# The attention product of a decoder layer: issued for each key slot by itself, not for two slots together

## The chip, the cores and the metric

The kernel runs on one core of a Trainium2 chip. The metric is the device time of one execution in microseconds (us). The change is to one engine's order of work; inputs, outputs and arithmetic are the same.

## What is computed

One decoder layer with post-normalization, for 8 sequences of 256 tokens and width 128 in float32: self-attention with relative positions (16 heads of width 8), cross-attention of the 256 tokens to 1601 context rows (16 heads of width 8), and a feed-forward layer of 8 experts with a router. The change is inside cross-attention:

```python
q = _split(Q @ Wq.T)
k = _split(K @ Wk.T)
v = _split(V @ Wv.T)
scores = jnp.einsum('bhsd,bhtd->bhst', q, k) / jnp.sqrt(jnp.float32(DIM_K))
attn = jax.nn.softmax(scores, axis=-1)
out = jnp.einsum('bhst,bhtd->bhsd', attn, v)
...
x = _layernorm(x + _L0_attn_ref(x, ...), axis=-1)
x = _layernorm(x + _L0_xattn_ref(x, ctx_1024, ctx_1024, ...), axis=-1)
x = _layernorm(x + _L0_ffn_ref(x, ...), axis=-1)
```

## The kernel before, in words

Cross-attention is the backbone of the program. The 16 heads of a sequence are taken in 4 groups of `QH` = 4 heads (in the code a group is a quad, numbered `q`), and the 1601 context rows in `TT` = 13 blocks of 128 rows, the last of which overlaps the one ahead of it. One group of heads with one block of context rows is a **slot**: 13 slots a group, 52 a sequence, `STEPS` = 416 in all. A slot is numbered `j`, its block in the group is `t = j % TT`.

Each engine has a program of its own (L591 and behind), and all of them walk over the same slots, `for j in range(J0, J1)`. What TensorE issues in a slot (L1484 to L1500):

- `unit(a)`, `unit(c)`, `unit(d)` (L1281): up to three matrices of scores, tokens by 512 context rows, in one of two PSUM banks (`b_mx`). VectorE reduces each to a maximum per token (`reduce`, L1061, L1069). They are made `LEAD` = 22 slots ahead of the slot that needs the maximum. A group has `UQ` = 26 of them, and tables (`FIRST_CHUNKS` L244, `CHUNKS`) and for the last sequence a rule over `shares` (L233) set how many stand in each slot.
- `scores(n)` and `scores(m)` (L1304): the scores of slot `j + 1`, transposed (context rows by tokens), two heads in each, in one of three PSUM banks (`b_sc`). The maximum is subtracted inside the matmul by extra rows. ScalarE turns each into exponentials in one of 6 SBUF buffers `pr` (`probs`, L902, L914). The scores number `n` wait until exponential `n - 3` has been made.
- the jobs `one` and `two`: all else, moved into the slots by tables of positions (`WHEN`, `FIRST`): the self-attention of the next sequence (`qe`, `sc`, `pt`, `pv`), projections, transposes, the router.
- `attend(j)` (L1321): the attention product of slot `j`, values times exponentials, which this change is about.

`attend` gives each of the 4 heads a matmul with 9 output rows (8 of values and one of ones, for the sum of the softmax), 256 columns, in float32. The four heads write into four quadrants of one bank `b_o`, at partitions 0, 32, 64 and 96, and accumulate over the 13 slots of the group. In the trace a float32 matmul like this is two records, so a slot's product is 8 records. When the 13 slots are done, ScalarE copies the bank (`keep_quad`, L916, L918), and the next group's first product waits for that copy.

The lines that wait and signal in `attend`:

```python
if t == 0:
    wait_past(pe, s_oc, q)          # the copy of the group before
...
pe.wait_ge(s_ex, 2 * j + 2)         # both exponentials of slot j
for k in range(QH):
    n = 2 * j + k // 2
    last = mm(quadrant(b_o, k), vb[:, b % 2, t, g * QH + k, :],
              pr[:, n % NPR, k % 2 * S:(k % 2 + 1) * S], start=t == 0, stop=t == TT - 1, shared=True)
last.then_inc(s_pv, 1)
```

Before the change slot 0 of a group issues no product; slot 1 issues those of slots 0 and 1, slot 3 those of 2 and 3, and so on to slot 11, and slot 12 issues its own.

Of the kernel before, what the change touches and what calls it, by code (L numbers as in the profile page):

```python
# [7 lines left out]
def decoder_layer(nc, x, ctx_in, w_self, pos_emb, w_cross, w_router, w1, w2, out):  # L8
# [10 lines left out]
    H = D // HD  # L19
    R = pos_emb.shape[0] // 2  # L20
    E, _, FF = w1.shape
    ST = S // P
    TT = -(-TK // P)
# [43 lines left out]
    def in_two(j):  # L67
        return [[job[1:] for job in sorted(plan.get(2 * j + i, ()), key=lambda job: job[0])] for i in range(2)]
# [220 lines left out]
    with ctx:  # L289
# [235 lines left out]
        def wait_kept(eng, name, b, arg=0):  # L525

            k, u = place_of[(name, b, arg)]
            eng.wait_ge(s_kept[k], u + 1)
# [8 lines left out]
        def wait_past(eng, s, v):  # L537
            if v > 0:
                eng.wait_ge(s, v)
# [36 lines left out]
        def quadrant(bank, q):  # L576
            return bank[q * QUAD:q * QUAD + V1, 0:S]
# [6 lines left out]
        def units(j):  # L584

            n0, n1 = first_unit.get(j, (0, 0))
            return [n0 + i if n0 + i < n1 else None for i in range(3)]

        def halves(j):

            n = 2 * (j + 1)  # L591
            return (n, n + 1) if 0 <= n < 2 * STEPS else (None, None)
# [671 lines left out]
        def _(pe):  # L1264
# [13 lines left out]
            def mm(dst, lhsT, rhs, start=True, stop=True, shared=False):  # L1278
                return nc.tensor.matmul(dst, lhsT, rhs, start=start, stop=stop, skip_group_check=shared)  # L1279

            def unit(n):  # L1281
                if n is None:
                    return
                b, g, i, st, c = unit_of(n)
                bank = b_mx[n % 2]
                if n == 0:
                    pe.wait_ge(s_onesk, 16)
                if n < 2 and used[3 + n]:
                    pe.wait_ge(s_kept[3 + n], used[3 + n])
                if i == 0:  # L1290
                    pe.wait_ge(s_kl[g], 16 * NP * (b + 1))
                    pe.wait_ge(s_ql[g], 32 * (b + 1))
                wait_past(pe, s_mr, n - 1)
                if c < QH * NFC:
                    h, c0 = g * QH + c // NFC, c % NFC * CH
                    last = mm(bank[:, 0:CH], qs[:, h, st * P:(st + 1) * P], ks[:, h, c0:c0 + CH])
                else:
                    for k in range(QH):
                        h = g * QH + k
                        last = mm(bank[:, k * RST:(k + 1) * RST], qs[:, h, st * P:(st + 1) * P],  # L1300
                                  ks[:, h, NFC * CH:TK])
                last.then_inc(s_mw, 1)

            def scores(n):  # L1304
                if n is None:
                    return
                q, t = n // (2 * TT), n // 2 % TT
                b, g = q // NQ, q % NQ
                if t == 0 and n % 2 == 0:
                    pe.wait_ge(s_ml[g], 16 * NP * (b + 1))  # L1310
                if n < 3 and used[n]:
                    pe.wait_ge(s_kept[n], used[n])

                wait_past(pe, s_ex, n - 2)
                t0 = t * P if t < TT - 1 else LAST0
                for k in range(2):
                    h = g * QH + n % 2 * 2 + k
                    last = mm(b_sc[n % 3][:, k * S:(k + 1) * S], ks[:, h, t0:t0 + P], qs[:, h, :])
                last.then_inc(s_sw, 1)

            def attend(j):  # L1321
                if not 0 <= j < STEPS:
                    return
                q, t = j // TT, j % TT
                b, g = q // NQ, q % NQ
                if t == 0:

                    wait_past(pe, s_oc, q)
                    for c in (2, 3):
                        wait_kept(pe, "vp", b, c)  # L1330
                pe.wait_ge(s_ex, 2 * j + 2)
# [5 lines that stand above are left out]
# [145 lines left out]
            for j in range(J0, J1):  # L1482
                one, two = in_two(j)
                a, c, d = units(j)  # L1484
                n, m = halves(j)
                unit(a)
                scores(n)
                for each in one:
                    job(*each)
                unit(c)  # L1490
                scores(m)
                for each in two:
                    job(*each)
                unit(d)

                t = j % TT
                if t % 2:
                    attend(j - 1)
                if t % 2 or t == TT - 1:
                    attend(j)  # L1500

            def transposes(e):
                pe.wait_ge(s_ei[e], 16 * NR)
# [62 lines left out]
```

## Time and profile before

| | |
|---|---|
| median of 3 runs | 1044.71 us |
| lowest and highest | 1042.21 and 1048.0 us |
| the profiled execution's own time | 1044.44 us |
| its span in the profile | 1042.70 us |
| TensorE busy | 931.3 us, 89% of the span |
| VectorE busy | 753.7 us, 72% |
| ScalarE busy | 672.3 us, 64% |
| GpSimd busy | 378.2 us, 36% |

The profile is of one execution. PE is TensorE's matmuls, PEld its weight loads, which run beside them, DVE is VectorE, ACT ScalarE, POOL GpSimd. A matmul's recorded duration contains its latency, so that a row of many overlaps with the next; what a matmul costs in a stream is the distance from its start to the next start. Idle time in brackets is that of the row's engine just before it, with what released it. The slots run from about 153 us to 956 us of the span. Ahead of them stand the first sequence's projections and self-attention, behind them the experts.

### The profile page before, as it was taken

The page shows a single profiled execution, that of the slowest core. Times are in us where ns is not written, and L with a number is a line of the kernel's source. Part 1 is how long each engine was busy: PE and PEld are TensorE (multiplying, and loading weights), DVE is VectorE, ACT ScalarE, POOL GpSimd, SP SyncE. Part 2 cuts the span into 40 slices and gives each one's busy share as a digit, 9 for nine tenths or more (in the row PEclk, how much of TensorE's full clock was granted, in tenths as well). Part 3 has the DMA queues.
Part 4 walks back from the last instruction along what each step waited for, and adds up shares of the span by engine and source line. Part 5 has one row for each costly group of instructions (what it writes and reads, how often), then busy time and mean ns, then how long its engine had stood idle before and what let it go on. Part 6 is the DMA issues. An engine that isn't in the chain of part 4 may idle for free. (4 is left out here: it accounts for less than half of the span.)

```text
span 1042.7 us, 23922 instructions
## 1 busy us (share of the span) xinstructions
PE 931.3 (89%) x8674; PEld 544.2 (52%) x8674; DVE 753.7 (72%) x1949; ACT 672.3 (64%) x1372; POOL 378.2 (36%) x542
## 2 busy tenths in 40 slices
PE   5345589999999999999999999999999999997593
PEld 4233255556655665556555655565556444443373
DVE  7333587777888787878787888788878888872263
ACT  3334247777777877787777777777777676676120
POOL 5416234342454235423542254335322200210165
PEclk9878899999999999999999999999999999999697
DMA  6965771775076516751576147613751112021230
GB/s 184 270 203 168 228 232 47 222 222 171 25 224 199 188 39 189 224 189 51 160 246 192 55 144 242 212 54 118 232 173 43 56 47 80 7 82 36 61 102 18
DMA packets 125233, 146.98 MB, mean 141 GB/s; under 512 B 10971, under 2 KB 110916, under 8 KB 122812
## 3 DMA queue, kind: packets, MB, share of 16 engines
q1 hardware_dynamic: 121803, 140.46, 42.9%
q0 software_dynamic: 1920, 4.39, 1.2%
q8 instruction: 70, 1.15, 0.5%
q10 hardware_dynamic: 1392, 0.60, 0.2%
q14 instruction: 48, 0.39, 0.1%
HBM read 91.28 MB, written 53.95 MB: 139 GB/s over the span
## 5 line engine op out<-in xcount | busy, mean ns | idle before, releaser
L1069 DVE TENSOR_REDUCE mx<-bank 128x1 f32<-128x512 f32 x768 | 504.9, 687 | 136.7 <-PE bank L1279 133.3
L914 ACT ACTIVATE pr<-bank 128x512 f32<-128x512 f32 x832 | 465.4, 601 | 172.9 <-PE bank L1279 164.5
L1279 PE MATMUL bank<-ks_raw,qs 128*128 128x512 bf16 (+1 forms) x1024 | 312.1, 338 | 19.4 <-DVE mx L1069 12.3
L1279 PE MATMUL bank<-qs,ks_raw 128*128 128x256 bf16 x1664 | 308.2, 273 | 3.8 <-ACT pr L914 2.4
L574 POOL TENSOR_TENSOR zp<-zp,smx 128x512 f32<-128x512 f32 x116 | 120.5, 1039 | 295.5 <-DVE smx L1118 295.5
L1279 PE MATMUL bank<-pr,vb 128*9 128x256 f32 x3328 | 221.6, 380 | 0.1
L1279 PEld LDWEIGHTS bank<-qs,ks_raw 128*128 128x128 bf16 x1664 | 156.0, 98 | 100.4 <-ACT pr L914 18.6
L1279 PEld LDWEIGHTS bank<-ks_raw,qs 128*128 128x128 bf16 x1024 | 89.5, 98 | 148.4 <-DVE mx L1069 91.0
L1118 DVE CUSTOM_DVE_ANT_0 zp<-bank,bias_raw 128x256 f32<-128x256 f32 x240 | 91.1, 418 | 41.7 <-DMA bias_raw<-d_rel 36.0
L1279 PEld LDWEIGHTS bank<-pr,vb 128*9 128x9 f32 x3328 | 68.9, 89 | 95.3 <-issue 37.8
L976 ACT ACTIVATE pT<-bank 128x512 f32<-128x512 f32 x128 | 76.8, 600 | 48.4 <-PE bank L1339 48.3
L1339 PE MATMUL bank<-ident,zp 128*128 128x128 f32 x480 | 76.4, 284 | 28.9 <-POOL zp L574 28.9
L972 ACT COPY qe<-bank 128x512 f32<-128x512 f32 x120 | 71.7, 598 | 18.1 <-DMA d_rel<-qe 10.9
L1339 PEld LDWEIGHTS bank<-ident,zp 128*128 128x128 f32 x480 | 58.1, 147 | 35.4 <-POOL zp L574 30.5
L1279 PE MATMUL bank<-estack,sq 128*128 128x256 bf16 x256 | 49.8, 278 | 1.6 <-DMA sq<-d_sq 1.6
L1279 PE MATMUL bank<-sk,sq 128*128 128x256 bf16 x256 | 50.3, 279 | 0.0
L1279 PE MATMUL bank<-ks_raw 128*128 128x128 f32 (+2 forms) x256 | 45.3, 331 | 1.2 <-ACT ks_raw L1012 1.2
L792 POOL TENSOR_SCALAR rs<-mv 128x2 f32<-128x2 f32 x16 | 3.6, 224 | 109.6 <-DVE mv L1052 109.6
L543 POOL CAST mp<-m 8x128 bf16<-8x128 f32 x32 | 9.3, 291 | 90.2 <-ACT m L989 90.2
L1279 PEld LDWEIGHTS bank<-ks_raw 128*128 128x128 f32 (+1 forms) x256 | 34.3, 182 | 8.7 <-issue 3.9
L543 POOL CAST kp<-k 128x400 bf16<-128x400 f32 (+1 forms) x32 | 16.6, 520 | 56.1 <-ACT k L900 55.9
L1279 PE MATMUL bank<-pT,sv 128*9 128x256 f32 x512 | 33.6, 380 | 2.7 <-issue 2.7
(189 smaller groups left out, 914.4 us busy)
## 6 DMA issues: line engine op xcount, KB each, us to landing
bias_raw<-d_rel SPq DMA_DIRECT2D x64, 512.0 KB, 4.7
d_rel<-qe SPq DMA_DIRECT2D x120, 256.0 KB, 3.6
ks_raw<-d_k SPq DMA_DIRECT2D x96, 300.8 KB
d_k<-kp SPq DMA_DIRECT2D x24, 401.0 KB, 4.9
ctxs<-in_ctx_dram SPq DMA_DIRECT2D x8, 768.0 KB, 5.3
qs<-d_q SPq DMA_DIRECT2D x32, 144.0 KB
sq<-d_sq SPq DMA_DIRECT2D x29, 144.0 KB
sk<-d_sk SPq DMA_DIRECT2D x87, 48.0 KB
```

The source lines that it names most:

```text
L543: e.tensor_copy(part(0), src).then_inc(s, 1)
L574: return eng.tensor_tensor(z, z, smx[:, h, :].unsqueeze(2).to_broadcast([P, ST, S]), ALU.subtract)
L792: nc.gpsimd.tensor_scalar(rs, mv, eps, None, ALU.add).then_inc(s_rch, 1)
L914: nc.scalar.activation(pr[:, n % NPR, :], b_sc[n % 3][:, :], ACT.Exp, scale=SCALE).then_inc(s_ex, 1)
L972: nc.scalar.copy(qe_of[b][g % 2][:, :, i, :], bank[:, :].rearrange("p (t s) -> p t s", t=ST)).then_inc(done, 1)
L976: nc.scalar.activation(pT[:, arg % QH, :], bank[:, :], ACT.Exp, scale=SCALE).then_inc(done, 1)
L1069: nc.vector.tensor_reduce(mx4[:, h, st, c % NFC:c % NFC + 1], bank[:, 0:CH], AX, ALU.max).then_inc(s_mr, 1)
L1118: last = nc.vector.tensor_tensor_reduce(out=self_scores(b, h)[:, st, :], in0=bank[:, st * S:(st + 1) * S], in1=bias[:, g % 2, st, h % QH, ...
L1279: return nc.tensor.matmul(dst, lhsT, rhs, start=start, stop=stop, skip_group_check=shared)
L1339: return nc.tensor.transpose(bank, src, ident[:])
```

## The change

After each slot's work TensorE issues that slot's product. Nothing else is edited.

```diff
@@ -1492,12 +1492,7 @@
                 for each in two:
                     job(*each)
                 unit(d)
-
-                t = j % TT
-                if t % 2:
-                    attend(j - 1)
-                if t % 2 or t == TT - 1:
-                    attend(j)
+                attend(j)
```

For slots outside 0 to 415 `attend` returns at once. The products of slots 0, 2, 4, 6, 8 and 10 of each group are issued one slot earlier than before; those of slots 1, 3, 5, 7, 9, 11 and 12 stay in the slot in which they were. ScalarE's and VectorE's orders are the same as before.

On TensorE, in the middle of the program, where the outputs of self-attention are transposed (the trace's rows at 500 us are this place). In these rows `pr,vb` is the attention product, `ks_raw,qs` with 512 columns a matrix for VectorE's maximum, `qs,ks_raw` the scores for ScalarE, `estack,sq` relative positions and `ident,sob` a transpose; an instruction of the product stands for two records of the trace. Before:

```order
L1279 MATMUL bank<-ks_raw,qs 128x512
L1279 MATMUL bank<-qs,ks_raw 128x256 x2
L1279 MATMUL bank<-estack,sq 128x256 x2
L1279 MATMUL bank<-ks_raw,qs 128x512
L1279 MATMUL bank<-qs,ks_raw 128x256 x2
L1339 MATMUL bank<-ident,sob 128x128 x4
L1279 MATMUL bank<-ks_raw,qs 128x512
L1279 MATMUL bank<-qs,ks_raw 128x256 x2
L1279 MATMUL bank<-ks_raw,qs 128x512
L1279 MATMUL bank<-pr,vb 9x256 x8
L1279 MATMUL bank<-ks_raw,qs 128x512
```

And now:

```order
L1279 MATMUL bank<-ks_raw,qs 128x512
L1279 MATMUL bank<-qs,ks_raw 128x256 x2
L1279 MATMUL bank<-estack,sq 128x256 x2
L1279 MATMUL bank<-pr,vb 9x256 x4
L1279 MATMUL bank<-ks_raw,qs 128x512
L1279 MATMUL bank<-qs,ks_raw 128x256 x2
L1339 MATMUL bank<-ident,sob 128x128 x4
L1279 MATMUL bank<-ks_raw,qs 128x512
L1279 MATMUL bank<-qs,ks_raw 128x256 x2
L1279 MATMUL bank<-ks_raw,qs 128x512
L1279 MATMUL bank<-pr,vb 9x256 x4
L1279 MATMUL bank<-ks_raw,qs 128x512
```

The block of 8 instructions has become two of 4, with a slot's other work between them.

On TensorE again, in the last sequence, at the change from one group to the next (`ident,ob` transposes the outputs of cross-attention). Before:

```order
L1279 MATMUL bank<-qs,ks_raw 128x256 x2
L1279 MATMUL bank<-pr,vb 9x256 x4
L1279 MATMUL bank<-ks_raw,qs 128x512
L1279 MATMUL bank<-qs,ks_raw 128x256 x4
L1339 MATMUL bank<-ident,ob 128x128 x4
L1279 MATMUL bank<-ks_raw,qs 128x512
L1279 MATMUL bank<-qs,ks_raw 128x256 x2
L1279 MATMUL bank<-ks_raw,qs 128x512
L1279 MATMUL bank<-qs,ks_raw 128x256 x2
L1279 MATMUL bank<-ks_raw,qs 128x512
L1279 MATMUL bank<-pr,vb 9x256 x8
```

And now:

```order
L1279 MATMUL bank<-qs,ks_raw 128x256 x2
L1279 MATMUL bank<-pr,vb 9x256 x4
L1279 MATMUL bank<-ks_raw,qs 128x512
L1279 MATMUL bank<-qs,ks_raw 128x256 x4
L1339 MATMUL bank<-ident,ob 128x128 x4
L1279 MATMUL bank<-pr,vb 9x256 x4
L1279 MATMUL bank<-ks_raw,qs 128x512
L1279 MATMUL bank<-qs,ks_raw 128x256 x2
L1279 MATMUL bank<-ks_raw,qs 128x512
L1279 MATMUL bank<-qs,ks_raw 128x256 x2
L1279 MATMUL bank<-ks_raw,qs 128x512
L1279 MATMUL bank<-pr,vb 9x256 x4
```

Slot 12's product stands alone in both. The next group's first product now comes after one slot of other work instead of two.

## Rows read from the trace of the kernel before

**Rows 1.** The page, part 1: busy time, share and instructions of each engine.

```profile
PE 931.3 (89%) x8674; PEld 544.2 (52%) x8674; DVE 753.7 (72%) x1949; ACT 672.3 (64%) x1372; POOL 378.2 (36%) x542
```

**Rows 2.** Busy time by stretch, from 280 and from 850 us.

```profile
core 0: us, PE busy (x) PEld busy (x) DVE busy (x) ACT busy (x) POOL busy (x), PEclk, DMA share, GB/s
...
280.00:755.00 475.00, 474.41 (x4664) 275.42 (x4662) 382.44 (x963) 366.93 (x754) 197.68 (x284) 1.00 0.51 162
...
850.00:950.00 100.00, 94.50 (x937) 43.96 (x933) 73.33 (x177) 70.63 (x143) 11.45 (x22) 1.00 0.17 55
```

**Rows 3.** TensorE in order of time (start, duration, operation), a pair.

```profile
501.02 0.38 PE L1279 MATMUL bank<-qs,ks_raw 128*128 128x256 bf16 x2
501.24 0.38 PE L1279 MATMUL bank<-ks_raw,qs 128*128 128x512 bf16 x1
501.55 1.05 PE L1279 MATMUL bank<-pr,vb 128*9 128x256 f32 x16
502.53 0.39 PE L1279 MATMUL bank<-ks_raw,qs 128*128 128x512 bf16 x1
```

**Rows 4.** Waits, 185 to 850 us: total, times, longest.

```profile
PE bank L1279 <- DVE mx L1069: 0.9, 2, 0.7
...
PEld bank L1279 <- DVE mx L1069: 52.7, 131, 1.0
PEld bank L1279 <- ACT pr L914: 22.5, 71, 0.5
```

**Rows 5.** The weight load behind the same pair, in order of time.

```profile
502.53 0.10 PEld L1279 LDWEIGHTS bank<-ks_raw,qs 128*128 128x128 bf16 x1 [0.43 <-DVE mx L1069]
```

**Rows 6.** TensorE in order of time, two single blocks (slot 12).

```profile
284.20 0.38 PE L1279 MATMUL bank<-ks_raw,qs 128*128 128x512 bf16 x1
284.51 0.62 PE L1279 MATMUL bank<-pr,vb 128*9 128x256 f32 x8
285.06 0.39 PE L1279 MATMUL bank<-ks_raw,qs 128*128 128x512 bf16 x1
...
336.39 0.38 PE L1279 MATMUL bank<-ks_raw,qs 128*128 128x512 bf16 x1
336.70 0.62 PE L1279 MATMUL bank<-pr,vb 128*9 128x256 f32 x8
337.25 0.61 PE L1279 MATMUL bank<-qs,ks_raw 128*128 128x256 bf16 x4
```

**Rows 7.** The product's records from 185 and from 850 us: shortest/median/longest ns, starts.

```profile
L1279 PE MATMUL bank<-pr,vb x2640: 379/379/386, 186.0 to 849.8; 128*9 128x256 f32 x189
...
L1279 PE MATMUL bank<-pr,vb x572: 379/379/386, 849.8 to 955.6; 128*9 128x256 f32 x191
```

**Rows 8.** Waits, 850 to 950 us.

```profile
PE bank L1279 <- ACT pr L914: 1.9, 7, 0.4
PE bank L1279 <- DVE mx L1069: 1.4, 5, 0.4
...
PEld bank L1279 <- DVE mx L1069: 21.1, 57, 0.7
PEld bank L1279 <- ACT pr L914: 9.3, 23, 0.7
```

**Rows 9.** TensorE, then ScalarE, in order of time, in the last slots.

```profile
933.82 1.05 PE L1279 MATMUL bank<-pr,vb 128*9 128x256 f32 x16
934.80 0.83 PE L1279 MATMUL bank<-qs,ks_raw 128*128 128x256 bf16 x6
935.88 0.39 PE L1279 MATMUL bank<-qs,ks_raw 128*128 128x256 bf16 x2 [0.25 <-ACT pr L914]
936.20 1.05 PE L1279 MATMUL bank<-pr,vb 128*9 128x256 f32 x16
...
937.62 2.06 ACT L914 ACTIVATE pr<-bank 128x512 f32<-128x512 f32 x4 [0.32 <-PE bank L1279]
```

**Rows 10.** ScalarE in order of time, near the blocks of rows 6.

```profile
283.83 0.60 ACT L914 ACTIVATE pr<-bank 128x512 f32<-128x512 f32 x1
...
337.38 0.37 ACT L918 COPY ob<-bank 128x256 f32<-128x256 f32 x1
```

## The prediction, made before the changed kernel ran

> **What bounds the kernel now.** I read the totals by engine first, then the busy time by stretch, then the waits, then the order of time. TensorE has the most busy time, 931.3 us of a span of 1042.7, against 753.7 for VectorE and 672.3 for ScalarE [rows 1]. The stretches say where this matters. From 280 to 755 us TensorE is busy for 474.41 of 475.00 us at a granted clock of 1.00 (the 2.4 GHz level), while VectorE has 382.44 and ScalarE 366.93 [rows 2]. From 850 to 950 us it is 94.50 of 100. How many of the products fall into these stretches is counted below; it is nearly all.
>
> Busy is not proof of streaming, so I look at starts. In steady work a score matrix of 512 columns starts 0.22 us after the two of 256 ahead of it [rows 3]; the same 0.21 to 0.22 us recurs all through the stretch. That is the matmuls' own pace. In the same rows an attention block is different: the matmul ahead of it started 0.31 us earlier instead of 0.22, and the next plain matmul starts 0.98 us after the block's start.
>
> The waits look as if VectorE and ScalarE held TensorE up, and this has to be read with care. Between 185 and 850 us the weight loads sat idle 52.7 us for VectorE's reductions and 22.5 us for ScalarE's exponentials, but the matmuls themselves only 0.9 us [rows 4]. The weight load runs ahead of the matmuls, and after every attention block it is idle for 0.43 us whatever released it [rows 5]: a wait put down to VectorE there hides inside the 0.98 us. It is no lost time of its own.
>
> **What the change does to the work.** Every instruction stays. ScalarE and VectorE have the same order as before, and so have the transfers. There are 32 groups of four heads with 13 slots each, 416 slots. A pair of slots (2 times 4 products, 16 records in the trace) was issued at slots 1, 3, 5, 7, 9 and 11, and one slot alone (8 records) at slot 12: 7 blocks in a group, 224 in all. Now there are 13 in a group, 416 in all: 192 more places where TensorE goes from full-width matmuls to the products with 9 output rows and back.
>
> **The price of one more block.** The trace has both forms, so nothing has to be guessed. The single block at slot 12: the matmul ahead starts 0.31 us before it, the next one 0.55 us behind its start, 0.86 in all, read alike at 284.51 and 336.70 us [rows 6]. The pair: 0.31 and 0.98, 1.29 in all [rows 3]. The second half of a pair thus costs 1.29 - 0.86 = 0.43 us, and the single block costs its 0.43 too plus the plain matmul's own 0.22 ahead of it, which leaves 0.86 - 0.43 - 0.22 = 0.21 us for going there and back. Two singles with their two matmuls ahead take 1.72 us, a pair with its own and one more plain matmul 1.29 + 0.22 = 1.51 us, again 0.21 apart. 192 blocks at 0.21 us are **40.3 us**. The bounds: 0.12 us, if only the part behind the block (0.55 - 0.43) grew, gives 23.0; 0.22, by the other rounding of these rows, gives 42.2. I take 0.21, because the singles are the very thing that the change makes more of, and the one at 284.51 stands behind a plain score matmul, as most of the new ones will.
>
> The Trainium skill, page "TensorEngine Tiling (Array Packing)", section "Key Properties", says that changing the tiling mode, not just the tile, drains TensorE. The 9-row products go to four 32-partition quadrants, the matmuls around them use the full array, so by that rule each further block pays a drain; this speaks against the change, and the trace agrees, with the 0.31 and 0.55 us of the sentences above.
>
> Where these 192 fall: of the product's 3328 records (416 times 8), 2640 start between 185 and 850 us and 572 behind that [rows 7]. So some 152 new blocks (32 us) lie in the saturated stretch, 33 (7 us) behind it and 7 ahead of it.
>
> **What comes back.** Work on the other engines now starves less in bursts: a pair kept the score banks from being refilled for about a microsecond. That is no gain in itself, since neither is the bound. It becomes one only where TensorE in turn waited for them. The rows bound it. Below: the matmuls' own idle time, 0.9 us from 185 to 850, and 1.9 + 1.4 = 3.3 from 850 to 950 [rows 4, 8], 4.2 together. Above: the weight loads' idle time for VectorE and ScalarE less the 0.43 us behind each block. That is 75.2 us less some 150 times 0.43, leaving 10.7, and 30.4 us less some 31 times 0.43, leaving 17.1 [rows 4, 8], 27.8 together; the blocks counted here are my estimate from the counts of idle times (202 and 80) and of blocks (some 178 and 35). One piece can be worked out. In the last 20 slots there are no reductions, only scores and products: two slots take 936.20 - 933.82 = 2.38 us, in which three score matmul groups follow the pair at once and the fourth starts 1.08 - 0.65 = 0.43 us late for ScalarE, which then has 2.06 us of exponentials and 0.32 us of idle time [rows 9]. Two slots with single blocks would be 2 times (0.22 + 0.31 + 0.55) = 2.16 us, above ScalarE's 2.06, so they may run at 2.16: against a base raised by 0.21 to 2.59 that gives back 0.43 us ten times, 4.3. Of the other stalls I take 2 us between 850 and 922 and 3 from the long stretch, in all 9.3. That is nearer to the lower bound because weight loads come some 0.1 to 0.2 us ahead of their matmul, so that part of each idle time is hidden, and because slots with three reductions close together remain: the numbers of reductions in each slot are tables and rules that the change leaves as they are, made for light and heavy slots in turn.
>
> **What might be late next.** Two waits move. The product of an even slot now comes a slot earlier and waits for that slot's exponentials. Before the single block at 284.51 us, in just this position, the last exponential had started at 283.83 and took 0.60 [rows 10]: it ended 0.08 us ahead of the block, and the block still started 0.31 us behind its predecessor. Behind the waiting product stand TensorE's next reductions' and scores' matmuls, so a late exponential would hold all. I cost it at nothing, with 0.08 us of cover as its weak point. Second, a group's first product now waits for ScalarE's copy of the group before (0.37 us) at the end of slot 0, not of slot 1. At 31 group changes this wait has at least 0.55 us and two score groups ahead of it. The tightest, of which the order has six, is that of 336.70 us [rows 6]: there the first product could start after 0.55 + 0.45 + 0.09 = 1.09 us, at 337.79, and the copy, from 337.38, ended at 337.75 [rows 10]. With some delay to hand it on I price these six at 0.1 us each, 0.5 in all, and the others at nothing. For the bound I take a late start as it stands in the last slots, 0.43 us for ScalarE [rows 9]: at all 31 changes it would be 13 us. Queues: the loads of keys and queries wait for whole groups of 13 products, whose last one stays in its place; SP and POOL see nothing new. PSUM and SBUF buffers come free earlier or at the same point, never later.
>
> **The sum.** The profiled execution took 1044.44 us, with a span of 1042.70; the median of the runs is 1044.71, so both bases are the same to 0.3 us. 1044.4 + 40.3 - 9.3 + 0.5 = 1075.9, told as **1076 us**, 3% slower.
>
> **The rivals.**
> *Full price and new waits.* TensorE's stalls stay, since they come from three reductions in a row, and some group changes or exponentials are late. For it: the 0.08 us of cover [rows 10]. Against it: the single blocks of today show no late start. From 1044.4 + 40.3 = 1085 to 1044.4 + 40.3 + 13 = 1098. Chance 0.22.
> *Larger give-back.* The even spread removes most of what the weight loads waited for: 1044.4 + 40.3 - 27.8 = 1057, or much the same with the 0.12 us price and the forecast's give-back (1044.4 + 23 - 9 = 1058). For it: in the last 100 us reductions and exponentials are the two chief causes of idle weight loads [rows 8]. Against it: 0.9 us of matmul idle in 665 us [rows 4]. Chance 0.15.
> *No price, so not slower.* What surrounds a block might grow with the number of matmuls in it, as a queue of signals or results would, and not with the blocks: then 0.21 us belongs to 16 records, 0.013 each, two blocks of 8 cost together what one of 16 costs, and only the give-back is left, 1044.4 - 9 = 1035. It decides in its favour if a block of 8 pays under 9 / 192 = 0.05 us more than its half of a pair. Against it: the blocks of 8 in the trace pay 0.21, the same as those of 16 [rows 3, 6]. Chance 0.05, with mistakes of my reading of the starts in it. The Trainium skill has such a rule, "TensorE: Matmul & The Clock Gate", section "The cost: per-tile semaphore tail": a tail of 25 + 4.7 per tile + 26.3 per signal, in ns. With each record as a tile, an estimate by that page is 153 ns for a pair (two signals) and 89 for a single, so 25 ns for each split and 5 us in all, 1040 in place of 1076; the rows do not agree, for a pair and a single have the same excess.
> That the change doesn't do what it says is excluded: the order shows the single blocks.
>
> **How the numbers follow.** The forecast, a price near 0.21 with a give-back between 2 and 20 us, has 0.58: 1065 to 1083. The rivals have 0.22, 0.15 and 0.05. The range of 8 in 10 takes part of both same-sided rivals: 1060 to 1092. About 0.5% (5 us) is what a measurement of this kernel can tell from no change. Only the last rival gives anything but slower, and half of it would be clear of 0.5%: faster 0.02, same 0.03, slower 0.95.
>
> **What would show it.** In the changed kernel's profile, some 415 blocks of 8 records with 0.31 us ahead and 0.55 behind; TensorE still busy for over 99% of the long stretch; its weight loads idle 0.43 us some 190 times more, which is most of 80 us on that row and no lost time; less idle time of the matmuls in the last 100 us; the product's and reductions' own durations unchanged, 379 ns and 687 ns. The long stretch should take about 32 - 3 us more, and two of the last slots about 2.16 us in place of 2.38. I am wrong if singles start later than 0.31 us behind their predecessor (an exponential or the copy is late), if the excess is not 0.21, or if TensorE's stalls elsewhere shrink by more than 20 us.

## The result, and the profile after

The changed kernel takes 1080.72 us (median of 4 runs, 1079.37 to 1082.85), the kernel before beside it 1044.31. The ratio is 1.035, with a 95% interval of 1.0319 to 1.0381: 36.4 us slower. The prediction was 1076, range 1060 to 1092. The profiled execution took 1081.54 us with a span of 1079.8, 37.1 us more than that of before.

The totals and the two stretches, as in [rows 1] and [rows 2]:

```profile
PE 952.9 (88%) x8539; PEld 521.4 (48%) x8674; DVE 767.9 (71%) x1949; ACT 693.4 (64%) x1372; POOL 377.4 (35%) x542
```

```profile
core 0: us, PE busy (x) PEld busy (x) DVE busy (x) ACT busy (x) POOL busy (x), PEclk, DMA share, GB/s
280.00:755.00 475.00, 461.24 (x4379) 249.06 (x4451) 371.98 (x936) 360.37 (x717) 185.96 (x267) 1.00 0.47 149
850.00:950.00 100.00, 93.67 (x873) 40.47 (x880) 80.40 (x164) 66.96 (x131) 12.74 (x30) 1.00 0.15 49
```

Weight loads are 8674 as before, matmul records 8539 in place of 8674. So 135 matmuls ran that have no record, and TensorE's busy time is too low by theirs. All are of one kind, `ks_raw,qs`, the matrices for the maximum. The rows in order of time show one of them:

```profile
387.13 0.62 PE L1279 MATMUL bank<-pr,vb 128*9 128x256 f32 x8
387.69 0.39 PE L1279 MATMUL bank<-ks_raw,qs 128*128 128x512 bf16 x1
387.91 0.38 PE L1279 MATMUL bank<-qs,ks_raw 128*128 128x256 bf16 x2
...
396.56 0.38 PE L1279 MATMUL bank<-sk,sq 128*128 128x256 bf16 x2
396.87 0.62 PE L1279 MATMUL bank<-pr,vb 128*9 128x256 f32 x8
397.64 0.38 PE L1279 MATMUL bank<-qs,ks_raw 128*128 128x256 bf16 x2 [0.16 <-issue]
```

Behind the block at 387.13 the next matmul starts 0.56 us later, as the prediction read it. Behind that at 396.87 stands 0.77 and an idle time of 0.16: 0.55 and one matmul of 512 columns whose record is missing. Its weight load is there, in the view of the weight loads, with the 0.43 us of every block:

```profile
396.87 0.12 PEld L1279 LDWEIGHTS bank<-pr,vb 128*9 128x9 f32 x8 [0.21 <-ACT pr L914]
397.42 0.10 PEld L1279 LDWEIGHTS bank<-ks_raw,qs 128*128 128x128 bf16 x1 [0.43 <-DVE mx L1069]
397.43 0.31 PEld L1279 LDWEIGHTS bank<-qs,ks_raw 128*128 128x128 bf16 x2
```

The waits from 185 to 850 us, as in [rows 4]:

```profile
PEld bank L1279 <- issue: 128.9, 402, 0.4
PEld bank L1279 <- DVE mx L1069: 63.4, 145, 0.6
PEld bank L1279 <- ACT pr L914: 32.3, 100, 0.5
...
PE bank L1279 <- ACT pr L914: 4.9, 31, 0.2
PE bank L1279 <- issue: 4.8, 30, 0.2
PE bank L1339 <- DVE nmx L1079: 3.5, 11, 0.4
```

The two rows of PE with 0.16 us each (4.9 in 31, 4.8 in 30) are such missing records and no waits. The third is real: the transpose of the maxima (`ident,nmx`) now stands idle for VectorE at 11 places, up to 0.4 us, and the kernel before has no such row for the matmuls in this stretch. It happens twice in a sequence. Here is one of the two places, before and after the change (the 0.16 is a missing record again):

```profile
400.03 0.38 PE L1279 MATMUL bank<-qs,ks_raw 128*128 128x256 bf16 x2
400.40 0.27 PE L1339 MATMUL bank<-ident,nmx 128*8 128x128 f32 x1
```

```profile
414.53 0.38 PE L1279 MATMUL bank<-qs,ks_raw 128*128 128x256 bf16 x2 [0.16 <-ACT pr L914]
415.33 0.27 PE L1339 MATMUL bank<-ident,nmx 128*8 128x128 f32 x1 [0.42 <-DVE nmx L1079]
```

The transpose starts 0.80 us behind the scores ahead of it in place of 0.37, so 0.43 later. At the other place it is 0.60 (at 385.40 us) in place of 0.22 (at 372.37 us before). Together that is 0.81 us of new waiting a sequence.

**Where the time went.** ScalarE copies the product's bank once in a group (L918). The distance between two copies is the time of 13 slots, and it repeats from one sequence to the next within 0.02 us, so it resolves what the total does not. For the third sequence:

```profile
285.20 0.37 ACT L918 COPY ob<-bank 128x256 f32<-128x256 f32 x1 [0.25 <-PE bank L1279]
391.54 0.37 ACT L918 COPY ob<-bank 128x256 f32<-128x256 f32 x1 [0.25 <-PE bank L1279]
```

in the kernel before, 106.34 us apart, and after the change

```profile
293.67 0.37 ACT L918 COPY ob<-bank 128x256 f32<-128x256 f32 x1 [0.25 <-PE bank L1279]
405.44 0.37 ACT L918 COPY ob<-bank 128x256 f32<-128x256 f32 x1 [0.25 <-PE bank L1279]
```

111.77 us: 5.43 more for 24 more blocks, 0.226 each. Over the span, from the starts of the 32 copies:

| part of the span | before | after | difference | blocks added | at 0.21 each |
|---|---|---|---|---|---|
| to the copy of the first group | 179.13 | 182.51 | 3.4 | 6 | 1.3 |
| the next 21 groups | 557.05 | 585.25 | 28.2 | 126 | 26.5 |
| the 8 groups behind them | 187.10 | 194.86 | 7.8 | 48 | 10.1 |
| the last 2 groups | 32.72 | 31.48 | -1.2 | 12 | 2.5 |
| behind the last copy | 86.7 | 85.7 | -1.0 | 0 | 0 |
| sum | 1042.7 | 1079.8 | 37.1 | 192 | 40.3 |

(The first row varies by itself: in the other kernels below with quadrants it lies between 178.1 and 180.6. The one with even tables, whose order is the changed kernel's up to there, has 179.5, so most of the 182.5 belongs to this one execution.) In the long middle nothing came back on balance. In the last two groups, more did than was paid. There two slots now take 977.98 - 975.80 = 2.18 us against 2.38 in [rows 9]. TensorE's matmuls follow each other without idle time, and ScalarE makes eight exponentials in one row:

```profile
975.80 0.62 PE L1279 MATMUL bank<-pr,vb 128*9 128x256 f32 x8
976.35 0.61 PE L1279 MATMUL bank<-qs,ks_raw 128*128 128x256 bf16 x4
976.89 0.62 PE L1279 MATMUL bank<-pr,vb 128*9 128x256 f32 x8
977.44 0.61 PE L1279 MATMUL bank<-qs,ks_raw 128*128 128x256 bf16 x4
977.98 0.62 PE L1279 MATMUL bank<-pr,vb 128*9 128x256 f32 x8
```

```profile
975.68 4.37 ACT L914 ACTIVATE pr<-bank 128x512 f32<-128x512 f32 x8
```

With the pairs, four exponentials in a row took 2.06 us [rows 9]. At 0.60 each they started 0.49 apart, and eight at that pace would take 4.0. Here eight take 4.37 and start 0.54 apart, four in TensorE's two slots of 2.18. So ScalarE could go faster and follows TensorE, whose own work sets the pace.

### The profile page after: what moved, and what is told of

Read it like the earlier page. It is cut to its first block and busy times, and to the rows that moved or that the text cites. A ratio compares the mean times of both kernels' runs of the same rounds, so it can differ in the third digit from the quotient of the medians.

```text
span 1079.8 us, 23787 instructions
## 1 busy us (share of the span) xinstructions
PE 952.9 (88%) x8539; PEld 521.4 (48%) x8674; DVE 767.9 (71%) x1949; ACT 693.4 (64%) x1372; POOL 377.4 (35%) x542
## 5 line engine op out<-in xcount | busy, mean ns | idle before, releaser
L1069 DVE TENSOR_REDUCE mx<-bank 128x1 f32<-128x512 f32 x768 | 512.5, 688 | 169.3 <-PE bank L1279 143.5
L914 ACT ACTIVATE pr<-bank 128x512 f32<-128x512 f32 x832 | 478.6, 597 | 185.8 <-PE bank L1279 175.7
L1279 PE MATMUL bank<-ks_raw,qs 128*128 128x512 bf16 (+1 forms) x889 | 263.4, 332 | 12.3 <-DVE mx L1069 8.6
L1279 PE MATMUL bank<-pr,vb 128*9 128x256 f32 x3328 | 257.7, 381 | 3.7 <-ACT pr L914 1.8
L574 POOL TENSOR_TENSOR zp<-zp,smx 128x512 f32<-128x512 f32 x116 | 120.5, 1039 | 311.4 <-DVE smx L1118 311.4
L1118 DVE CUSTOM_DVE_ANT_0 zp<-bank,bias_raw 128x256 f32<-128x256 f32 x240 | 91.2, 419 | 37.1 <-DMA bias_raw<-d_rel 31.7
L1279 PEld LDWEIGHTS bank<-pr,vb 128*9 128x9 f32 x3328 | 49.4, 88 | 97.1 <-issue 56.2
```

Of the source, the lines that this page charges most:

```text
L574: return eng.tensor_tensor(z, z, smx[:, h, :].unsqueeze(2).to_broadcast([P, ST, S]), ALU.subtract)
L914: nc.scalar.activation(pr[:, n % NPR, :], b_sc[n % 3][:, :], ACT.Exp, scale=SCALE).then_inc(s_ex, 1)
L1069: nc.vector.tensor_reduce(mx4[:, h, st, c % NFC:c % NFC + 1], bank[:, 0:CH], AX, ALU.max).then_inc(s_mr, 1)
L1118: last = nc.vector.tensor_tensor_reduce(out=self_scores(b, h)[:, st, :], in0=bank[:, st * S:(st + 1) * S], in1=bias[:, g % 2, st, h % QH, ...
```

## The experiments

Theory: TensorE pays some 0.21 to 0.23 us each time it goes from full-width matmuls to quadrants and back, and in the long middle it is the bound, so all of it shows. Rivals: a block pays for its own sake (waits, signals, the start of a new kind of work), or the loss is late exponentials and copies. Ten kernels ran, in three sets, each set beside runs of the kernel before (median 1044.02, 1045.53 and 1044.28 us).

### Is it the switch to quadrants?

`e3_full_pairs` and `e4_full_singles`: the kernel before and the changed one with one edit each, the same in both. They change the computation: each head's product takes the values of 14 heads, and the bank's rows mean something else.

```diff
-                    last = mm(quadrant(b_o, k), vb[:, b % 2, t, g * QH + k, :],
+                    last = mm(b_o[0:14 * V1, k % 2 * S:(k % 2 + 1) * S],
+                              vb[:, b % 2, t, 0:14, :].rearrange("p h d -> p (h d)"),
```

> The kernel before with another product: each head's matmul takes 14 heads' values as its 126 weight columns and writes to 126 rows of the bank, so that it uses the whole width of the array and no quadrant. The number of matmuls, their 256 columns and float32 stay; the attention output is another one than the layer's. The four matmuls of a slot no longer run beside each other: 4 x 0.43 = 1.71 us for a slot in place of 0.43, so about 1044 + 416 x 1.28 = 1577 us less the 224 x 0.21 = 47 us of the blocks if their price comes from the change to quadrants and back, 1530; 1577 if it comes from something else. VectorE and ScalarE are then far from being the bound.

> The changed kernel with the same full-width product as the run with pairs. Theory 1, the price of a block is the switch between the full array and quadrants: there is none left, and this run takes the same time as the pairs, within 5 us. Theory 2, every block has a price for its own sake (signals, waits, the first weight load of another kind): 192 x 0.21 = 40 us more than the pairs.

Measured: pairs 1529.23 us, singles 1518.48 (ratios to before 1.4648, 1.4619 to 1.4676, and 1.4549, 1.4521 to 1.4578). With the product at full width, 192 more blocks cost nothing; the singles are even 10.7 us faster, more than the 5 us within which they were expected. A block for its own sake would have made them 40 slower. The rows of the singles show it at the edge of a block:

```profile
702.42 0.38 PE L1279 MATMUL bank<-qs,ks_raw 128*128 128x256 bf16 x2
702.63 1.89 PE L1279 MATMUL bank<-pr,vb 128*126 128x256 f32 x8
...
704.79 0.27 PE L1340 MATMUL bank<-ident,nmx 128*8 128x128 f32 x1
704.90 0.38 PE L1279 MATMUL bank<-qs,ks_raw 128*128 128x256 bf16 x2
705.12 0.38 PE L1279 MATMUL bank<-estack,sq 128*128 128x256 bf16 x2
705.34 1.89 PE L1279 MATMUL bank<-pr,vb 128*126 128x256 f32 x8
707.07 0.38 PE L1279 MATMUL bank<-ks_raw,qs 128*128 128x512 bf16 x1
```

The matmuls ahead start 0.21 and 0.22 us before the block, not 0.31, and the next one starts 1.73 us behind it, which is 8 times 0.216. There is no 0.09 ahead and no 0.12 behind. The pairs' 1529 also meets the sum in the expectation, in which 224 blocks of the kernel before lose their 0.21 us. The edit also makes the weights wider, 126 columns in place of 9, so narrow weights alone are a rival. The rows speak against it: the transpose of the maxima at 704.79 us has 8 weight columns and no quadrant, and the next matmul starts 0.11 us behind it, with no excess. So the price is the switch between the full array and quadrants, and the even spread without it is a gain. Whether the change of the array's division costs this, or the four products that run beside each other, these runs do not separate.

### Late exponentials, late copies

`e2_slot_later`: each product a slot later than in the changed kernel.

```diff
-                attend(j)
+                if j % TT:
+                    attend(j - 1)
+                if j % TT == TT - 1:
+                    attend(j)
```

> Each product a slot later than in the changed kernel, that of slot 12 behind that of slot 11: 12 blocks in a group, 384 in all, and no product waits for fresh exponentials or, in slot 0, for the copy of the bank. By the price of a block alone, 32 x 0.21 = 6.7 us less than the changed kernel: 1074. If in addition late exponentials cost the changed kernel something (its matmuls' idle time of 5.5 us for ScalarE between 185 and 870 us says so), 4 to 6 us more come off: 1068 to 1070. If blocks had no price and only the late exponentials did, it would be near 1045.

Measured: 1076.16 us, ratio 1.0311 (1.0289 to 1.0334). One sequence takes 110.86 us between copies, 4.52 more than before for 20 more blocks: 0.226 each, exactly the changed kernel's. By price alone 1074 was expected, and the further 4 to 6 us did not come off. Freshness of the exponentials costs nothing that these rows resolve; the idle time that I took for it in this expectation was the missing records. The matmul's wait for the maxima is the same here (3.9 us at 12 places from 185 to 850 us).

### More slots in a block

`e1_five_blocks`: blocks of 3, 3, 3, 2 and 2 slots.

```diff
-                t = j % TT
-                if t % 2:
-                    attend(j - 1)
-                if t % 2 or t == TT - 1:
-                    attend(j)
+                for k in reversed(range({2: 3, 5: 3, 8: 3, 10: 2, 12: 2}.get(j % TT, 0))):
+                    attend(j - k)
```

> Products issued after slots 2, 5, 8, 10 and 12 of each group, for 3, 3, 3, 2 and 2 slots together: 160 blocks in place of 224. If each block costs TensorE 0.21 us beside its matmuls, this takes 64 x 0.21 = 13.4 us off, and with some stalls of ScalarE (its six buffers come free a slot later) the time is 1031 to 1037, likeliest 1033. If the price went by the number of matmuls, nothing would come off and the stalls would make it 1044 to 1055.

Measured: 1117.87 us, ratio 1.0714 (1.069 to 1.0738): the expectation missed by 85 us. The price of the block itself is as it should be, 1.41 us for 24 records against 0.55 for 8 and 0.98 for 16, so 0.43 for each slot and 0.12 behind each block:

```profile
499.70 1.48 PE L1279 MATMUL bank<-pr,vb 128*9 128x256 f32 x24
501.11 0.39 PE L1279 MATMUL bank<-ks_raw,qs 128*128 128x512 bf16 x1
```

But ScalarE starves ahead of it:

```profile
497.13 0.60 ACT L976 ACTIVATE pT<-bank 128x512 f32<-128x512 f32 x1
500.45 0.60 ACT L914 ACTIVATE pr<-bank 128x512 f32<-128x512 f32 x1 [2.71 <-PE bank L1279]
```

The 6 buffers hold three slots. With three in a block, the exponentials of the slot behind it can't be written until its first product is done, and all that stands behind them in ScalarE's queue is late, the side copies that TensorE waits for among it. The matmuls in turn idle: from 185 to 850 us 9.7 us at 10 transposes of the maxima and 11.3 at 24 other places for VectorE's reductions, against none and 0.9 before. That two slots in a block are the most that 6 buffers carry is argued from this; longer blocks with more buffers were not tried.

### The tables

`e8_even_tables`: the changed kernel with two reductions in each slot of the second to seventh sequence.

```diff
-                count = CHUNKS[q % NQ][i]
+                count = 2
```

> The changed kernel with two score matrices for the maximum in every slot of the second to seventh sequence, in place of the tables with 0 to 3 that were made for light and heavy slots in turn. The prediction laid the small give-back on these tables. In the long stretch TensorE's matmuls are idle only some 10 us, so at best 5 to 8 us come off: 1073 to 1076. If the stretch is bound by TensorE's own work, nothing comes off: 1079 to 1083. If the tables also balance the side work of each slot, it gets slower, to 1090.

Measured: 1081.82 us, ratio 1.0346 (1.0314 to 1.0378), no difference from the changed kernel. A sequence takes 112.29 us, 0.5 more. These tables don't hold back a gain that an even spread of the reductions would free. Its profile is also the cleaner witness: with 414 single blocks of 8 records it has all 8674 matmul records.

### Only the end

`e6_end_singles`: the kernel before, with singles in the last 26 slots only.

```diff
                 t = j % TT
+                if j >= STEPS - 2 * TT:
+                    attend(j)
+                    continue
                 if t % 2:
```

> The kernel before, with each slot's product by itself in the last 26 slots only: 12 more blocks. By price alone 2.5 us slower, 1046.5. By what the two profiles show for the last two groups (0.39 and 0.85 us shorter in the changed kernel) there the whole price and more comes back, since ScalarE had been late after the pairs: 1 us faster, 1043. The difference is at the edge of what the times can tell; the copies of the bank in the profile tell it to 0.1 us: the last two groups 1.2 us shorter together if the give-back lies there.

Measured: 1043.70 us beside 1045.53, ratio 0.9979 (0.996 to 0.9998). The last two groups take 17.32 and 14.16 us in place of 17.70 and 15.02, 1.2 less together, as expected; all others are as before. The give-back of the last two groups lies in these slots alone and is more than their whole price.

### Fewer switches

The self-attention products (`pv`) are blocks of quadrants too. If they stand beside an attention product, one switch serves both. `e5_beside` moves them to slots with a pair (and what hangs on them up to two slots later), `e7_both` adds the singles at the end:

```diff
-        "pv": (40, 49, 58.25, 67),
-        "so": (50, 68),
+        "pv": (40.5, 50.5, 59.5, 68.5),
+        "so": (51, 70),
...
-                for each in two:
-                    job(*each)
+                for each in two:
+                    if each[0] != "pv":
+                        job(*each)
                 unit(d)
+                for each in two:
+                    if each[0] == "pv":
+                        job(*each)
```

> The kernel before, with pairs, in which each self-attention product (32 blocks of the same quadrant form, with a price of their own so far) is moved a fraction of a slot to a slot with an attention product and issued right ahead of it, and what hangs on it up to two slots later. 26 of the 32 now stand against a block, so TensorE goes to quadrants and back 229 times in place of 255. If the price is the switch: 26 x 0.21 = 5.5 us less, 1038 to 1040. If every block of matmuls pays by itself, no difference: 1044 within 2.

> Both edits of this set together: the self-attention products beside the attention products and single blocks in the last 26 slots. If both theories hold, their gains add up: 1037 to 1039, below both the kernel before and the changed one. If either fails, 1040 to 1045.

Measured: 1055.71 us (ratio 1.0098, 1.0068 to 1.0129) and 1053.41 (1.0075, 1.0054 to 1.0097), both slower where 1038 to 1040 and 1037 to 1039 were expected. The switch is saved (229 trips in the trace in place of 255), but the product now waits:

```profile
375.93 0.41 PE L1339 MATMUL bank<-ident,xall 128*128 128x128 f32 x2
376.72 1.05 PE L1279 MATMUL bank<-pT,sv 128*9 128x256 f32 x16 [0.39 <-DVE smx L1118]
377.58 1.05 PE L1279 MATMUL bank<-pr,vb 128*9 128x256 f32 x16
378.57 0.39 PE L1279 MATMUL bank<-ks_raw,qs 128*128 128x512 bf16 x1
```

From one block to the other are 0.86 us, 2 times 0.43, with nothing between. Ahead of them TensorE idles 0.39 us until VectorE has read the side bank. A sequence takes 108.0 us, 1.7 more than before: 1.3 and 0.4 in two of the four groups, and none on balance in the others. That the moved chain behind the product causes it there is argued.

`e9_behind` therefore moves each by less than half a slot, to the end of the slot ahead, behind the attention product there, and nothing else; `e10_behind_end` has the singles at the end as well:

```diff
-        "pv": (40, 49, 58.25, 67),
+        "pv": (39.99, 48.99, 57.99, 66.99),
...
-                    job(*each)
+                    if each[0] != "pv":
+                        job(*each)
                 unit(d)
-
                 t = j % TT
-                if t % 2:
+                if t % 2 and j < STEPS - 2 * TT:
                     attend(j - 1)
-                if t % 2 or t == TT - 1:
+                if t % 2 or t == TT - 1 or j >= STEPS - 2 * TT:
                     attend(j)
+                for each in two:
+                    if each[0] == "pv":
+                        job(*each)
```

> The kernel before, with pairs, in which each self-attention product moves by less than half a slot only, from the start of its slot to the end of the slot ahead, right behind the attention product that stands there; nothing that hangs on it moves. TensorE goes to quadrants and back 229 times in place of 255. If the switch is the price and no new wait comes: 26 x 0.226 = 5.9 us less, about 1038 to 1040, and each group but those with a wait is 0.22 us shorter between two copies of the bank. If the earlier product waits for its exponentials as in the first try, 1043 to 1050.

> The same, and single blocks in the last 26 slots, which made the last two groups 0.38 and 0.86 us shorter in an earlier run. If the gains add up, 1.2 us below the run without them: 1037 to 1039, faster than the kernel before by 0.5 to 0.7%.

Measured: 1040.22 us beside 1044.28, ratio 0.9966 (0.9949 to 0.9983), and 1038.98, ratio 0.9951 (0.9927 to 0.9975). A sequence takes 105.83 us, 0.51 less than before, of the 0.9 that four switches less would give; where the other 0.4 went was not traced. The last is the fastest of all, 5.3 us below the kernel before it and 42 below the changed one.

## Why the prediction was right

- **The bound.** Right. TensorE sets the pace of the long middle: a sequence shows all of the 5.1 us that 24 more blocks should cost, and 0.3 more.
- **The price.** The mechanism is right and the size nearly: 0.21 us was read, and the 21 groups of the middle give 28.2 / 126 = 0.224, or 2.7 us more over 192 blocks. The block itself has not grown: the median start of the next matmul stays at 0.55 us behind it, and the matmul ahead starts 0.31 us before it where it has 512 columns, 0.20 where it has 256 (0.22 and 0.11 without a block). What is over, 0.3 us a sequence, is net new waiting. The prediction named two waits that move, exponentials and the copy, and left out the one that came: the transposes of the maxima, 0.81 us a sequence.
- **The give-back** is the term that was mis-sized. It was put at 9.3 us: 3 from the middle, 2 behind it, 4.3 from the last 20 slots. The middle gave none on balance. By the sum of a sequence some 0.5 us did come back (5.1 for the blocks and 0.81 of new waiting, of which 5.43 show), about 2.6 us in the 21 groups and near the 3 that were put down. The new waits for the maxima took this and more. Which waits shrank is not shown. The 8 groups behind it gave 10.1 - 7.8 = 2.3 at the price of 0.21, and the last two groups 3.7. Of this last one the working was right too: 2.16 us for two slots foreseen and 2.18 measured, set by TensorE as foreseen. So 6.0 of the 9.3 us are found, with nothing for the middle. The profile's 37.1 us against the forecast's 31.5 are 3.3 of give-back not found, 1.7 of new waiting in the middle (28.2 less 26.5), and 1.1 from the first group and from what stands behind the last copy, less the 0.5 put down for the copy. Those 1.1 are luck of one execution, not the change.
- **The waits that moved.** Late exponentials: priced at nothing, and the run a slot later agrees. The copy at six tight group changes: the weight loads waited for it at six places (1.4 us in all), but at 348.77 us the product started 0.56 us behind the first of its four predecessors, against 0.54 in the last slots, where no copy is awaited. Six times 0.02 is 0.1 us. The last group change, which was priced at nothing, waits 0.2 us for the copy. Of the 0.5 us 0.3 are found.
- **The rivals.** The price by the number of matmuls, which would have made it 1035, falls with blocks of 8, 16 and 24 records that all pay 0.12 us behind them. The larger give-back, up to 27.8 us, falls too: at the price of 0.21 the last ten groups gave back 6.0 and the middle less than nothing. The full price with new waits (1085 and more) was nearer than the forecast in the middle, and wrong at the end.
- **The signs.** "Busy for over 99% of the long stretch" failed as written (461.24 of 475.00), mostly because of the missing records; in the run with even tables, which misses none, the same stretch has 470.79, 99.1%. The idle weight loads held: between 185 and 850 us they rose by 54.7 us on the row of issue and by 20.5 on those of VectorE and ScalarE, 75 in all, where 152 blocks at 0.43 make 65.

The rule that the prediction took from the Trainium skill, page "TensorEngine Tiling (Array Packing)", section "Key Properties", that changing the tiling mode drains TensorE, agrees with the two full-width runs: 0.09 us ahead of a block and 0.12 behind are there with quadrants and gone without. By the tail of tiles and signals in the Trainium skill, page "TensorE: Matmul & The Clock Gate", section "The cost: per-tile semaphore tail", a pair would pay 153 ns and a single 89, an estimate from that page's figures. The blocks pay 0.12 us behind them with 8, 16 and 24 records, and the measurement decides.

## What to carry to other kernels

Small matmuls that run beside each other in quadrants should stand together: here each trip between full width and quadrants cost 0.21 to 0.23 us, whatever its length, and other work in quadrants can share a trip. How many slots fit in one is set by the buffers between the engines; one slot more than 6 of them carried cost 10 us a sequence where 1.8 was to be saved. Where TensorE and ScalarE stand idle for each other in turn, as with the pairs in the last slots, the even spread is worth more than the trips, so the choice can be made stretch by stretch.

## What the runs showed beyond that

With the product at full width (126 columns) the singles beat the pairs by 10.7 us, so the spread itself helps as soon as it is free. Of the 13.5 us between the spans of their profiles, 3.8 fall into the 21 groups of the middle and 8.4 into the last ten groups.

A profile can lack matmul records. The changed kernel's lacks 135 of the 1024 of `ks_raw,qs`, 79 of them right behind an attention product, and there each looks like a wait of 0.16 us that did not take place; the count of weight loads tells them. It isn't the single blocks that do it: the run with even tables has as many and lacks none, while the full-width pairs lack 136 records and `e9_behind`, with pairs, 128. What decides it stays open.
